# Layer-norm scaling moved to GpSimd, statistics moved between units, maxima split in step 4, and loops written out

## What was changed

The scaling of the layer norm (subtract the mean, multiply by the reciprocal root) goes from VectorE to GpSimd, in the unmasked steps 4 to 7 of the odd units, and the embedding gathers of GpSimd go from step 4 to step 7. The statistics of the first norm go into `between`, those of the second into `back`, right behind each residual addition; the root operations go to step 2 of the odd units, the variance to step 9 of the even ones. The transposition of the maxima goes from step 1 to step 4, and its four split operations stand one before each of that step's four maxima. All loops of the towers and of the experts are Python loops now, so that each repeat has its own instructions.

```diff
@@ -270,13 +270,16 @@
 assert len(MAX_COUNT) == NS
 MAX_FROM = [sum(MAX_COUNT[:s]) for s in range(NS + 1)]
 MAXES = MAX_FROM[NS]
-TURN_AT, TURN_STEP = MAX_FROM[1], 1
+TURN_STEP = PLAIN[0]
+TURN_AT = MAX_FROM[TURN_STEP]
+TURN_PARTS = ["hi", "res", "mid", "lo"]
+assert MAX_COUNT[TURN_STEP] == len(TURN_PARTS)
 diags, rest = iter(DIAGS), iter(SMALL + WIDE)
 MAX_ORDER = [next(diags) if n == 2 else next(rest) for n in MAX_COUNT for _ in range(n)]
 assert sorted(MAX_ORDER) == sorted(DIAGS + WIDE + SMALL)
 
 TURN_BANK = 1
-max_bank = lambda k: k % 3 if k < TURN_AT else (2, 0)[k % 2] if k < TURN_AT + 4 else (k - 7) % 3
+max_bank = lambda k: (2, 0)[(k - TURN_AT) % 2] if 0 <= k - TURN_AT < 4 else (k - TURN_AT + TURN_BANK - (4 if k > TURN_AT else 0)) % 3
 
 MAX_AFTER, held = [], {max_bank(k): k - MAXES for k in range(MAXES - 3, MAXES)}
...
@@ -382,7 +385,8 @@
                      + [f"w{k}" for k in range(4)] + [f"p{n}" for n in range(4)] + ["gate"])
         b_act = Steps(sem("back_act"), ["zh0", "zh1", "zh2", "zh3", "ln", "rs", "p0", "p2"])
         b_dve = Steps(sem("back_dve"), [f"{a}{t}" for t in range(TILES) for a in ("rc", "y")] + ["zl0", "zl1", "zl2", "zl3"]
-                      + [f"a{k}" for k in range(4)] + norm_steps + ["p1", "p3", "gate"])
+                      + [f"{a}{x}" for k in range(4) for a, x in (("a", k), ("st", 2 * k), ("st", 2 * k + 1))]
+                      + norm_steps + ["p1", "p3", "gate"])
         h_loaded, h2_stored, x2_stored, x2T_stored = (Moves(sem(n)) for n in (
             "h_loaded", "h2_stored", "x2_stored", "x2T_stored"))
         first_loaded, const_loaded, const_made, ones_loaded, w_out_high = (sem(n) for n in (
@@ -424,7 +428,7 @@
                     front2(b + 2)
 
             batch(0, 2)
-            with eng.Fori(1, B - 2) as b:
+            for b in range(1, B - 2):
                 batch(b, 2)
             batch(B - 2, 1)
             batch(B - 1, 0)
...
@@ -578,7 +582,7 @@
                     half, ct = divmod(n, KT)
                     for x in range(4):
                         t = 4 * half + x
-                        pe.wait_ge(f_dve.sem, f_dve.by(f"xn{t}", b))
+                        pe.wait_ge(f_norm.sem, f_norm.by(f"xn{t}", b))
                         ins = pe.transpose(st[:, n, P * x:P * (x + 1)], hx[:, t, P * ct:P * (ct + 1)], identf[:])
                     ins.then_inc(f_pe.sem, 1)
                 readers = ("rc", "t1", "t2")
...
@@ -883,6 +887,24 @@
                         out=emb[:, t, 0:DIM], out_offset=None, in_=io["embed"],
                         in_offset=bass.IndirectOffsetOnAxis(ap=row_of[:, t:t + 1], axis=0),
                     ).then_inc(emb_loaded.sem, 16)
+
+            def norm_place(steps, run):
+
+                alone(pool, steps.sem, steps.by("n4", run), waited_pool)
+                if steps is f_dve:
+                    alone(pool, h_stored.sem, h_stored.by(run), waited_pool)
+                else:
+                    alone(pool, x2_stored.sem, x2_stored.before(run), waited_pool)
+
+            def norm_apply(steps, src, out, tiles):
+                done = f_norm if steps is f_dve else b_norm
+                for t in tiles:
+                    nc.gpsimd.tensor_scalar(out[:, t, :], src[:, t, :], mv[:, t, 0:1], rstd[:, t:t + 1],
+                                            ALU.subtract, ALU.mult).then_inc(done.sem, 1)
+
+            def norm(steps, act_steps, run, src, out):
+                norm_place(steps, run)
+                norm_apply(steps, src, out, range(TILES))
 
             rows_of(1)
             alone(pool, f_pe.sem, f_pe.by("et1", 0), waited_pool)
...
@@ -915,11 +938,18 @@
 
                             nc.gpsimd.affine_select(out=at, in_=at, compare_op=ALU.is_ge, fill=0.0, base=0,
                                                     pattern=[[0, 2], [1, P]], channel_multiplier=-1).then_inc(a_mask.sem, 1)
-                    elif ahead and s == PLAIN[0]:
-                        gather(b + 2, range(4 * q, 4 * q + 4))
+                    else:
+                        x = PLAIN.index(s)
+                        if beside:
+                            steps, act_steps, run, src, out = beside
+                            if x == 0:
+                                norm_place(steps, run)
+                            norm_apply(steps, src, out, (2 * x, 2 * x + 1))
+                        if ahead and x == len(PLAIN) - 1:
+                            gather(b + 2, range(4 * q, 4 * q + 4))
 
             nothing = lambda *_: None
-            in_order(pool, nothing, nothing, front2, nothing, attend, nothing, nothing)
+            in_order(pool, nothing, norm, front2, nothing, attend, nothing, nothing)
 
 
         @block.vector
...
@@ -964,34 +994,15 @@
                 tt(rstd[:], rstd[:], tmp[:], ALU.mult).then_inc(steps.sem, 1)
                 dve.wait_ge(steps.sem, steps.by("n4", run))
 
-            def norm_place(steps, run):
-
+            def norm_input(steps, run):
+                dve.wait_ge(f_act.sem, f_act.by("h3", run))
+
+            def norm(steps, act_steps, run, src, out):
                 if steps is f_dve:
-                    dve.wait_ge(h_stored.sem, h_stored.by(run))
-                else:
-                    dve.wait_ge(x2_stored.sem, x2_stored.before(run))
-
-            def norm_apply(steps, run, src, out, tiles):
-                for t in tiles:
-                    ts(out[:, t, :], src[:, t, :], mv[:, t, 0:1], rstd[:, t:t + 1], ALU.subtract, ALU.mult).then_inc(steps.sem, 1)
-
-            def norm_done(steps, run):
-                dve.wait_ge(steps.sem, steps.by(f"xn{TILES - 1}", run))
-
-            def norm_input(steps, run):
-                if steps is f_dve:
-                    dve.wait_ge(f_act.sem, f_act.by("h3", run))
-                else:
-                    dve.wait_ge(b_dve.sem, b_dve.by("a3", run))
-
-            def norm(steps, act_steps, run, src, out):
-                norm_input(steps, run)
-                norm_stats(steps, run, src, range(TILES))
...
                 norm_var(steps, run)
                 norm_root(steps, act_steps, run)
-                norm_place(steps, run)
-                norm_apply(steps, run, src, out, range(TILES))
-                norm_done(steps, run)
 
             def front2(b):
                 for k in range(4):
...
 
-            def max_parts(u):
-
-                dve.wait_ge(t_pe.sem, t_pe.by("t", u))
-                dve.wait_ge(m_stored.sem, m_stored.before(u))
+            def max_part(u, part):
+
                 turned = sm[0:UH * TILES, 1, 0:P]
-                nc.vector.tensor_copy(m_parts[:, 0, :], turned).then_inc(t_dve.sem, 1)
-                dve.wait_ge(t_dve.sem, t_dve.by("hi", u))
-                tt(m_res[:], turned, m_parts[:, 0, :], ALU.subtract).then_inc(t_dve.sem, 1)
-                dve.wait_ge(t_dve.sem, t_dve.by("res", u))
-                nc.vector.tensor_copy(m_parts[:, 1, :], m_res[:]).then_inc(t_dve.sem, 1)
-                dve.wait_ge(t_dve.sem, t_dve.by("mid", u))
-                tt(m_parts[:, 2, :], m_res[:], m_parts[:, 1, :], ALU.subtract).then_inc(t_dve.sem, 1)
+                if part == "hi":
+                    dve.wait_ge(t_pe.sem, t_pe.by("t", u))
+                    dve.wait_ge(m_stored.sem, m_stored.before(u))
+                    nc.vector.tensor_copy(m_parts[:, 0, :], turned).then_inc(t_dve.sem, 1)
+                elif part == "res":
+                    dve.wait_ge(t_dve.sem, t_dve.by("hi", u))
+                    tt(m_res[:], turned, m_parts[:, 0, :], ALU.subtract).then_inc(t_dve.sem, 1)
+                elif part == "mid":
+                    dve.wait_ge(t_dve.sem, t_dve.by("res", u))
+                    nc.vector.tensor_copy(m_parts[:, 1, :], m_res[:]).then_inc(t_dve.sem, 1)
+                else:
+                    dve.wait_ge(t_dve.sem, t_dve.by("mid", u))
+                    tt(m_parts[:, 2, :], m_res[:], m_parts[:, 1, :], ALU.subtract).then_inc(t_dve.sem, 1)
 
             def maxima():
                 for u in range(2):
                     for k in range(MAXES):
                         if u and k == TURN_AT:
...
@@ -1069,29 +1085,17 @@
                     if not beside:
                         return
                     steps, act_steps, run, src, out = beside
-                    if q % 2 == 0:
-                        if s == 0:
-                            norm_input(steps, run)
-                        if s < TILES:
-                            norm_stats(steps, run, src, [s])
-                        if s == TILES:
-                            norm_var(steps, run)
-                    else:
-                        if s == 0:
-                            norm_root(steps, act_steps, run)
-                        if s == 2:
-                            norm_place(steps, run)
-                        if 2 <= s < TILES + 2:
-                            norm_apply(steps, run, src, out, [s - 2])
-                        if s == TILES + 2:
```

(104 more changed lines are left out.)

## The computation

```python
h = embed[hash(ids)] @ proj_w.T * scale               # (8, 1024, 256)
xn = layernorm(h)
q, k, v = per-head latent projections of xn, rotary on half of q and k   # 16 heads of 16
att = softmax(where(causal, q @ k.T * scale, -inf))
h = h + (att @ v).reshape(b, t, c) @ Wc
x = layernorm(h)
gate = topk(softmax(x @ gate_w.T), 2)                 # with capacity 1.25 * N * 2 / 8
y = sum over the chosen experts of w_e * (silu(x @ we_gate.T) * (x @ we_up.T)) @ we_down.T
h = h + y + (silu(x @ ws_gate.T) * (x @ ws_up.T)) @ ws_down.T
```

## Baseline

| | before |
|---|---|
| time, median of 3 runs | 2420.69 us (2419.4 to 2423.99) |
| the profiled execution: its own time | 2414.65 us |
| its span | 2412.9 us |
| PE (TensorE matmul) busy | 2071.9 us, 86% |
| DVE (VectorE) busy | 1513.6 us, 63% |
| ACT (ScalarE) busy | 1057.6 us, 44% |
| POOL (GpSimd) busy | 648.8 us, 27% |
| TensorE's mean granted clock | 0.937 |

### One profiled run, no edit

How to read it: one execution, slowest core, us unless ns; L and a number is a source line. 1 busy time by engine, 2 the same in 40 slices (tenths; PEclk the granted TensorE clock), 3 DMA queues, 4 the chain that set the end, 5 groups by cost and what they waited for, 6 DMA issues and landing times. The chain is left out here.

```text
span 2412.9 us, 41819 instructions
## 1 busy us (share of the span) xinstructions
PE 2071.9 (86%) x13253; PEld 1335.4 (55%) x13253; DVE 1513.6 (63%) x2905; ACT 1057.6 (44%) x1556; POOL 648.8 (27%) x959
## 2 busy tenths in 40 slices
PE   4598998998998998998998999759977998999890
PEld 4444364463454454454454443448766887888680
DVE  3587778777777777777778785372213454544463
ACT  1305646646646646646646556421113343433110
POOL 2103213213113113113112211126670100000776
PEclk9769999999999999999999999879988999999995
DMA  3425414514514514514414522135654243332786
GB/s 108 107 43 127 106 56 108 136 56 109 133 58 109 129 58 113 128 57 115 127 56 110 119 66 76 64 128 195 223 185 153 96 139 123 112 105 79 245 245 198
DMA packets 185408, 283.44 MB, mean 117 GB/s; under 512 B 22940, under 2 KB 152604, under 8 KB 178972
## 3 DMA queue, kind: packets, MB, share of 16 engines
q1 hardware_dynamic: 170876, 245.30, 36.5%
q0 software_dynamic: 14336, 35.67, 4.7%
HBM read 145.79 MB, written 135.00 MB: 116 GB/s over the span
## 5 line engine op out<-in xcount | busy, mean ns | idle before, releaser
L1033 DVE TENSOR_REDUCE mx<-sm 128x1 f32<-128x512 f32 (+3 forms) x1216 | 744.4, 656 | 133.2 <-PE sm L619 130.6
L840 ACT ACTIVATE prob<-st 128x1024 f32<-128x1024 f32 (+3 forms) x768 | 594.9, 812 | 345.1 <-PE st L665 338.6
L619 PE MATMUL sm<-ka,qa 96*128 96x128 bf16 (+3 forms) x2304 | 445.3, 286 | 51.6 <-DVE mx L1033 26.8
L665 PE MATMUL st<-qa,ka 99*128 99x512 bf16 (+3 forms) x1536 | 388.2, 336 | 40.2 <-ACT prob L840 16.0
L916 POOL TENSOR_SCALAR_AFFINE_SELECT prob<-prob 128x256 f32<-128x256 f32 x512 | 207.8, 407 | 796.3 <-ACT prob L840 791.6
L619 PEld LDWEIGHTS sm<-ka,qa 96*128 96x128 bf16 x2304 | 191.6, 100 | 354.5 <-DVE mx L1033 224.9
L680 PE MATMUL pv<-prob,v 128*32 128x512 f32 (+3 forms) x3072 | 329.4, 501 | 1.5 <-POOL prob L916 0.8
L665 PEld LDWEIGHTS st<-qa,ka 99*128 99x128 bf16 x1536 | 132.0, 99 | 194.9 <-ACT prob L840 81.0
L1492 POOL DMA_INDIRECT room<-expert_out,idx x128 | 127.7, 998 | 141.2 <-DMA expert_out<-eo 98.5
L899 POOL TENSOR_TENSOR parts<-prob,parts 128x512 bf16<-128x512 f32 x64 | 74.4, 1162 | 339.3 <-ACT parts L799 138.2
L1470 POOL DMA_INDIRECT queues<-row,idx x128 | 128.0, 1000 | 59.8 <-issue 38.0
(11 more groups left out here) (215 smaller groups left out, 3477.7 us busy)
## 6 DMA issues: line engine op xcount, KB each, us to landing
qk_parts<-parts SPq DMA_DIRECT2D x64, 384.0 KB, 3.1
ka<-qk_parts SPq DMA_DIRECT2D x192, 128.0 KB, 8.1
queues<-zero SPq DMA_DIRECT2D x32, 640.0 KB
xg<-queues SPq DMA_DIRECT2D x40, 512.0 KB, 3.9
expert_out<-eo SPq DMA_DIRECT2D x40, 512.0 KB, 2.9
qa<-qk_parts SPq DMA_DIRECT2D x32, 384.0 KB, 7.3
h_rows<-hx SPq DMA_DIRECT2D x8, 1024.0 KB, 4.4
qa<-qk_parts SPq DMA_DIRECT2D x32, 256.0 KB, 7.9
```

Of the source, the lines that this page charges most:

```text
L619: ins = pe.matmul(sm[:, max_bank(k), w * x:w * (x + 1)], qa[0:AUG, slot, hh, P * i:P * (i + 1)], ka[0:AUG, slot, hh, k0:k0 + w], start=par ...
L665: ins = pe.matmul(st[:, hh, off:BANK], ka[0:AUG + PARTS, q, hh, P * j:P * (j + 1)], qa[0:AUG + PARTS, q, hh, BANK * c + off:BANK * (c + 1) ...
L840: a(prob[:, n % 4, :, off:BANK], st[:, 2 * p:2 * p + 2, off:BANK], ACT.Exp).then_inc(a_exp.sem, 1)
L1033: nc.vector.tensor_reduce(mx[:, heads[0]:heads[-1] + 1, i, part], sm[:, max_bank(k), 0:w * len(heads)].rearrange("p (h k) -> p h k", k=w), ...
```

## On the chip

The kernel now needs 0.80% less time.

The changed kernel took 2398.26 us (median of 6 runs, 2394.07 to 2402.63) against 2418.00 us for the kernel before in 6 runs. The ratio is 0.9920, 95% interval 0.9899 to 0.9942: it is faster by about 20 us, where 43 us were forecast and 2398 us lies inside the range. The profiled execution took 2402.63 us.

A forecast was written before the change was run, and what follows sets the result against it. The prediction took TensorE to bound the first stage. Its terms, -20 (towers' jumps) - 12 (experts) - 3 (other loops) - 13 (maxima) + 5 (added delay), summed to -43 us: 2378 us, range 2350 to 2406.

The forecast's parts named there:

- TensorE bounds the towers, so only its own stalls count: First stage, to about 1530 us: TensorE is busy nearly throughout, so moved norm work and written-out loops pay only where it waits.
- Scaling takes about 0.6 us a tile on GpSimd; it is longer in the prologue and the tail, but the statistics gone from the tail make up for it: 0: Norm scaling on GpSimd: about 0.6 us per 256-column tile, eight tiles 5 us, fitting four unmasked steps; no net cost at the ends.
- Five us a jump in the towers, 20 us in four: Batch loop's end in the towers: writing out the loop saves 5 us at each of four repeats, 20 us.
- The gap before the first scores: At a batch loop's end TensorE sits 2.48 us before the next unit's first scores; no data explain it fully.
- The slow restart: After a towers jump: allowed for, with about 1 us for the v copies, in pricing each repeat at 5 us.
- 12 us in the experts, 3 elsewhere in the second stage: Experts' weight loads lose 14.8 us to issue in three waits, about 12 us off; shared loops and GpSimd's own loops, 3 us.
- Half of TensorE's 26.8 us of wait for maxima, 13 us: Towers: scaling leaving VectorE, moved statistics and separated split operations save half of TensorE's wait for maxima, 13 us.
- The moved statistics delay the v copies, under 6 us; 5 in the sum: After the last residual add, two statistics (0.83 us) delay the v copies in seven batches: under 6 us added.
- Slower, 2430 us, if scaling and gathers run into the masks: GpSimd's scaling and gathers run into step 8's masks: 4 us in each of 13 units, 52 us lost; slower 0.08.
- relief: Less work on VectorE and separated split operations in the towers shorten TensorE's wait for maxima: 13 us saved.

## Review

### Why the prediction was right in kind and wrong in size

The change made the kernel 20 us faster (2418.0 to 2398.3 us), where 43 us were forecast. The main cause is the loops: written out alone they take 25 us off (ratio 0.9895, interval 0.9862 to 0.9927). The split maxima take off about 9 more, and scaling on GpSimd in the prologue and the tail gives back 15. Together: -25 - 9 + 15 = -19 us.

- *TensorE bounds the towers, so only its own stalls count.* Right. With scaling beside the units on VectorE or on GpSimd, and at the ends on VectorE both times, the kernel took 2385.7 and 2383.1 us, the same within the intervals, though 1.2 us of GpSimd's time replaced 0.4 us of VectorE's for every tile.
- *Scaling takes about 0.6 us a tile on GpSimd; it is longer in the prologue and the tail, but the statistics gone from the tail make up for it: 0.* This is the step that failed, with 15 us. A tile took GpSimd 1.22 us and VectorE 0.40 us, so eight tiles took 9.6 us where VectorE took 2.7. In the tail TensorE can only wait for them: its wait for x rose from 9.6 to 14.7 us. With VectorE scaling there and the statistics still moved it was 7.7 us, so the missing statistics are worth 1.9 us against 7.0 for the slower scaling. In the prologue no statistics are gone, and nothing stood against the longer scaling: its first norm kept TensorE 5.1 us longer, and the first attention scores started 9.2 us later. The prologue's second norm cost nothing, as TensorE was waiting for a DMA. With these norms given back to VectorE the kernel took 2383.1 us. The 0.6 us was half of a two-input subtraction over 512 columns; an operation with two operands of one value per partition does not follow from that.
- *Five us a jump in the towers, 20 us in four.* With the towers' loop alone written out the kernel took 2405.3 us against 2421.9: 16 us (11 to 20). That this is near 20 is luck in part, as the reason did not hold. The gap before the first scores was put down to the jump; it stayed with every loop written out (18.4 us as v_next and issue before, 17.4 us as issue after), because ScalarE's four v copies of 2.04 us end there. The slow restart that was priced in shows neither: the four passes behind a jump had the granted clock 0.97 with and without jumps. What went is the second gap, 7.5 us in four, and the traces have those passes 8 to 9 us shorter in all, 2 us a jump. The other 7 us or so were not found in any row.
- *12 us in the experts, 3 elsewhere in the second stage.* The difference between all loops and the towers' loop is about 10 us, and may be 1 to 19, so the size is not settled. The reading was wrong: the term was read from the idle time of the weight loads (14.8 us in three waits), which is not TensorE's own. Its matmuls' wait at that place fell from 19.4 to 16.9 us only, and the stretch from the first to the last transposition of the experts from 387.0 to 381.9 us with the loops alone.
- *Half of TensorE's 26.8 us of wait for maxima, 13 us.* The wait fell by 16.5 us and the time by about 9. The split is enough for all of it: with the loops written out and the split alone the kernel took 2384.6 us and the wait was 9.9 us. On top of it neither the moved statistics nor the moved scaling added anything that can be measured.
- *The moved statistics delay the v copies, under 6 us; 5 in the sum.* No such loss was seen: with the loops written out and the maxima split, the kernel took 2385.7 us with the statistics moved and 2384.6 us without. This cost that did not come made up for a third of the 15 us at the ends, by luck.
- *Slower, 2430 us, if scaling and gathers run into the masks.* It did not happen: TensorE's sums waited 2.4 us in all for masks after and 0.8 us before. The nearest to it came from elsewhere: the changed kernel with all its jumps put back took 2431.6 us, so without the loops the change would have been a loss. There the norm and maxima work cost 13 us, against 5 us with the loops out. The traces put the larger part of that difference into TensorE's clock: in the four passes behind a jump it was busy 675.6 us at a granted clock of 0.95 with jumps, and 660.0 us at 0.98 without. Why the clock was lower stays open.

From the forecast to the measured change: -43 + 15 (the ends) + 10 (jumps, 25 us in place of 35) + 4 (relief, 9 in place of 13) - 5 (the delay that was not there) = -19 us.

### What to carry to other kernels

Move work to a slower engine only where something else runs beside it, or where the engine that needs the result waits for something longer anyway. Where the same helper also serves a start or an end that stands alone, leave that use on the fast engine. Of a wait at a jump, first name the data that arrive there; what stays with the loop written out was never the jump's, and idle time of weight loads is not idle time of matmuls. Short dependent operations on an engine that feeds another through a few buffers did better apart from each other, between the long ones, than in one block; here they also moved to a later step.

### What the runs showed of the hardware that was not expected

A subtract-and-multiply pass of GpSimd over 128x256 f32, with both scalars read per partition, took 1.22 us, three times VectorE's 0.403 us and about as long as its own two-input subtraction over 512 columns (1.16 us). The Trainium skill, "GPSIMD Engine Reference", section "Performance versus the Vector engine", has a ratio of 1.96 for a two-input addition; no run here did that one on both engines, and for this operation the measured 3.0 decides.

A jump shows plainest on VectorE: in the kernel before, its first operation of the next batch, the last step of the maxima (`nmax`), started behind 12.4 us of issue in four waits:

```profile
DVE nmax L1040 <- issue: 12.4, 4, 3.2
```

No such row is left after, nor with the towers' loop alone written out; with all jumps put back into the changed kernel it is there again with 12.8 us. These waits, about 3 us each, agree with the Trainium skill, "Runtime: NRT & Kernel Launch", section "Instruction fetch mechanics", which says that a taken branch out of the fetched window stalls until its target is fetched; that it is the fetch, no run here shows.

TensorE's granted clock falls to the lower level in short stretches with jumps and without. In both kernels it fell soon after TensorE had idled about 2 us for the v copies and taken up the scores. The busy times by stretch (the clock is the third number from the end), first the kernel before, then the changed one:

```profile
552.00:554.00 2.00, 2.00 (x10) 1.08 (x8) 1.12 (x2) 0.86 (x1) 0.00 (x0) 0.50 1.09 247
```

```profile
560.00:562.00 2.00, 2.00 (x9) 0.61 (x11) 1.69 (x4) 1.71 (x3) 0.81 (x2) 0.50 1.19 243
```

So 0.50 (1.2 of 2.4 GHz) comes without a jump too. Whether jumps add to it differs: the four passes behind a jump had 0.97 in the kernel before and 0.97 with its loops written out, but 0.95 in the changed kernel with jumps and 0.98 without.
